# Eight stages on one core: the norms at the stage seams, an angular batch seam, and fillers in the state-space stage

## The chip, the cores and the metric

One core of a Trainium2 chip runs the whole program in one launch. The metric is the device time of that launch in microseconds. Its engines are TensorE (PE, with its weight loads PEld), VectorE (DVE), ScalarE (ACT), GpSimd (POOL) and SyncE (SP), which issues the DMAs; each works through its own instructions in order, and they meet at semaphores.

## What is computed

Eight sublayers act in turn on x of shape (8, 512, 256), float32. Each is wrapped in the same way (the "sandwich"): layernorm in front, layernorm behind, residual sum.

```
for k in range(8):
    y = sublayer_k(layernorm(x))
    x = x + layernorm(y)          # layernorm without gain and bias, eps 1e-5
```

The sublayers are: 0 windowed attention, 1 a GELU MLP with ternary weights, 2 a state-space layer (selective scan with a causal convolution and a gate), 3 channel mixing (a gate r, squared ReLU), 4 causal attention by distance, 5 channel mixing again with other weights, 6 angular attention (keys and queries of one angle a head, a running sum over positions), 7 an MLP whose outputs go through five leaky integrate-and-fire steps. Batches are independent of each other in all of them.

## The kernel before

x stays in SBUF through the whole program: `g.x`, 32 tiles of 128 rows by 256, four tiles (`TT`) to a batch, eight batches (`NB`). `build` runs the eight stages one after the other; each is a function with one block of five engine programs, and between two blocks stands a barrier: no engine begins the next stage before all have ended this one. In a stage the eight batches go through a software pipeline, mostly the first and last batches written out and a loop between them. Order within an engine is the order written in its program. SP loads the weights of stage k+1 at the beginning of stage k (`look_ahead`) into one of two arenas, so weights are there when a stage begins.

The norm in front is `NormIn`, called `a` in each stage. `a.vector` is `statistics` (four `bn_stats`, L105, four `bn_aggr`, L108, one addition of eps, L110) and `normalise` (it waits for GpSimd's `rstd`, then four `tensor_scalar`, L118). `a.gpsimd` is the power -1/2 (L123). `a.tensor` transposes the four tiles on PE (L130), `a.scalar` copies them to `xnT` (L137). Some stages have lines of their own for the last two steps (L1474 in the state-space stage, L1777 in the mixing stages).

The norm behind is `NormOut`, called `z`, for the stage's output `o`: `z.vector` is `statistics` (L171, L174, L176) and `normalise` (L182, into `y`), `z.gpsimd` is `invert` (the power, L191) and `add` (four additions into x, L198). `z.free` waits until the adds of the batch before are done. The semaphore `added` counts them. `gpsimd_start` (L206) is GpSimd's first instruction in a stage.

At the end of every stage the last batch's output is evacuated (`add_bias` L324, `take_output` L769, ScalarE copies L1440, L2068 and L2474, `gate` L1713) and then `z.vector` and `z.gpsimd` run for batch NB - 1. At the beginning of every stage VectorE sets constants and runs `a.vector(eng, 0, first=True)`; PE's first instruction is the transposition of batch 0. In the GELU stage VectorE then makes the ternary weights (`limits`, `make_ternary`); in the mixing stages it normalises batch 1 and makes the mixing products (`mix`, L1705), which PE multiplies by W_r (L1821); in the spiking stage PE goes on to its first products (L1006).

The state-space stage has a part in each batch in which step sizes are spread over the partitions: `spread_steps` (L1500) waits for ScalarE's and VectorE's two parts of the step sizes and runs four products, of which ScalarE takes a copy (L1412) and an exponential (L1413) each; the third and fourth write the banks of the first and second. Behind it stand two input projections (`rows`, L1464), the sums inside the chunks (L1554), two more projections and the sums between the chunks (L1570), which VectorE adds up (L1248).

The angular stage has eight steps n a batch (four tiles, two halves): PE's `values` (L2514), VectorE's `key_values` (L2365, by the keys' cosines and sines), ScalarE's rounding `round_parts` (L2470), GpSimd's `rest_of_rounded` (L2430), PE's `running_sum` (L2537, L2540), VectorE's `weigh` (L2375), GpSimd's `add` (L2436). `denominators` (PE L2523, then seven steps on VectorE, L2382 to L2388) give the queries' weights. Behind them PE turns the heads and projects them (`turn_heads` L2549, `project` L2559), and ScalarE copies the output (L2474). At the end of a batch PE waits for the last output copy, and VectorE runs the output norm before the next batch's first `key_values`.

## Time and profile before

| | |
|---|---|
| median of three runs | 2545.87 us (2538.13 to 2546.44) |
| the profiled execution | 2543.3 us, of which 2541.6 are the span from first to last instruction |
| busy in the span | PE 2171.1 us (85%), DVE 1726.6 (68%), ACT 1057.4 (42%), POOL 957.6 (38%) |
| mean granted TensorE clock | 0.922 of full |
| stage lengths | 0: 246.6 (with loading), 1: 186.7, 2: 738.1, 3: 113.4, 4: 414.3, 5: 113.2, 6: 465.6, 7: 263.7 us |

Times are microseconds from the span's start. A row of the timeline gives an instruction's start, its time, engine, line, operation, what it writes and reads, how many were merged (x4), and in brackets how long the engine had been idle before it and whose end released it. Instructions of an engine overlap a little, so that the sum of such rows can exceed the time between them. A PE product of float32 shows as two records. The granted clock is a share of 2.4 GHz; it has two levels, 1.0 and 0.5 (1.2 GHz).

### The profile page before, as it was taken

How to read it: one execution, taken by the hardware profiler on the slowest of the kernel's cores; microseconds unless marked ns; L12 is line 12 of the kernel's file. 1: busy time of each engine (PE TensorE's matmuls, PEld its weight loads, DVE VectorE, ACT ScalarE, POOL GpSimd, SP SyncE). 2: the span in 40 equal slices, each digit the busy share in tenths (PEclk: the TensorE clock that was granted, in tenths of full speed). 3: DMA queues.
4: the chain of work that ended last, by engine and by line, in shares of the span. 5: the costliest groups of instructions: out<-in, count | busy, mean ns of one | idle time of the engine just before them, and what ended most of it. 6: DMA issues, size and time to landing. Idle time of an engine off the chain costs nothing. (4 is left out here: it accounts for less than half of the span.)

```text
span 2541.6 us, 54954 instructions
## 1 busy us (share of the span) xinstructions
PE 2171.1 (85%) x20802; PEld 1484.4 (58%) x20802; DVE 1726.6 (68%) x3759; ACT 1057.4 (42%) x1655; POOL 957.6 (38%) x845
## 2 busy tenths in 40 slices
PE   6997786888988988896969999959789999979995
PEld 4776775455655655565734454436566666656663
DVE  3665676577866777676857878759555555554887
ACT  3443553334233333433437667645233333323331
POOL 0212122445634545562312323223366655550111
PEclk9997897888988888898989999979799999999998
DMA  3001000000000000000000000010000000000000
GB/s 126 1 0 37 13 0 13 2 2 3 3 2 2 3 3 2 3 2 21 1 13 1 0 0 0 1 37 1 34 1 0 0 0 0 0 1 9 17 17 25
DMA packets 21606, 24.95 MB, mean 10 GB/s; under 512 B 3648, under 2 KB 20032, under 8 KB 21184
## 3 DMA queue, kind: packets, MB, share of 16 engines
q1 hardware_dynamic: 21440, 22.50, 2.7%
q8 instruction: 133, 2.18, 0.3%
q14 instruction: 33, 0.27, 0.0%
HBM read 18.30 MB, written 4.19 MB: 9 GB/s over the span
## 5 line engine op out<-in xcount | busy, mean ns | idle before, releaser
L191 POOL TENSOR_TENSOR l_out_rs<-l_out_ve,minus_half 128x4 f32<-128x4 f32 x64 | 67.6, 1056 | 624.2 <-DVE l_out_ve L176 624.2
L1937 DVE TENSOR_SCALAR l_wts<-l_psS,l_k_norm 128x384 f32<-128x384 f32 (+3 forms) x512 | 242.8, 543 | 69.5 <-PE l_psS L2187 69.0
L1464 PE MATMUL l_psT<-l_xnT,arena 128*128 128x512 f32 x512 | 265.4, 672 | 2.2 <-ACT l_dA L1413 2.2
L123 POOL TENSOR_TENSOR l_in_rs<-l_in_ve,minus_half 128x4 f32<-128x4 f32 x64 | 72.8, 1138 | 323.5 <-DVE l_in_ve L110 323.5
L1464 PEld LDWEIGHTS l_psT<-l_xnT,arena 128*128 128x128 f32 x512 | 106.8, 217 | 129.5 <-issue 117.1
L2430 POOL TENSOR_TENSOR l_kv_lo<-l_kv,l_kv_hi 128x1024 fp32r<-128x1024 f32 x64 | 151.8, 2381 | 51.3 <-ACT l_kv_hi L2470 51.3
L2076 ACT ACTIVATE l_wts<-l_wts,l_decay 128x1280 f32<-128x1280 f32 x128 | 166.2, 1359 | 6.8 <-DVE l_wts L1937 6.8
L171 DVE BATCH_NORM_STATS2 l_out_st<-l_o 128x6 f32<-128x256 f32 x192 | 69.4, 413 | 136.1 <-ACT l_o L2474 105.4
L198 POOL TENSOR_TENSOR x<-x,l_out_y 128x256 f32 (+1 forms) x192 | 144.0, 779 | 32.1 <-DVE l_out_y L182 32.1
L1517 PEld LDWEIGHTS l_psL<-l_Ct,l_Bt 64*64 64x64 f32 x6144 | 108.4, 145 | 62.7 <-issue 58.3
L2470 ACT CAST l_kv_hi<-l_kv 128x1024 fp32r<-128x1024 f32 x64 | 67.0, 1047 | 181.8 <-DVE l_kv L2365 181.0
L1517 PE MATMUL l_psL<-l_Ct,l_Bt 64*64 64x32 f32 x6144 | 116.3, 229 | 30.7 <-issue 18.2
L2001 POOL TENSOR_SCALAR_AFFINE_SELECT l_wts<-l_wts 128x512 f32<-128x512 f32 (+1 forms) x96 | 72.9, 789 | 184.4 <-ACT l_wts L2076 184.4
L1337 POOL TENSOR_TENSOR l_Bt<-l_Bt,l_tot 128x512 f32<-128x512 f32 x80 | 116.9, 1479 | 29.2 <-PE l_psL L1517 28.7
L118 DVE TENSOR_SCALAR l_xn<-x,l_in_mv,l_in_rs 128x256 f32 (+1 forms) x224 | 101.4, 515 | 37.4 <-POOL l_in_rs L123 36.8
L1006 PE MATMUL l_psH<-l_xnT,arena 128*128 128x512 f32 x256 | 120.2, 602 | 1.2 <-ACT l_xnT L137 1.2
L1014 PE MATMUL l_psO<-arena,l_h 128*128 128x256 f32 x512 | 118.3, 379 | 0.0
L2184 PE MATMUL l_psS<-l_q,l_kz 32*128 32x512 f32 (+3 forms) x1024 | 96.7, 469 | 24.0 <-DVE l_wts L1937 24.0
L2559 PE MATMUL l_psC<-arena,l_headsT 128*128 128x256 f32 x512 | 114.5, 379 | 0.0
L1014 PEld LDWEIGHTS l_psO<-arena,l_h 128*128 128x128 f32 x512 | 96.5, 190 | 30.5 <-issue 19.8
L2559 PEld LDWEIGHTS l_psC<-arena,l_headsT 128*128 128x128 f32 x512 | 95.4, 190 | 11.9
L130 PE MATMUL l_psT<-ident,l_xn 128*128 128x128 f32 x320 | 48.1, 300 | 62.1 <-DVE l_xn L118 54.9
(311 smaller groups left out, 5350.8 us busy)
## 6 DMA issues: line engine op xcount, KB each, us to landing
x<-x_dram SPq DMA_DIRECT2D x8, 512.0 KB, 7.3
arena<-l_W_dram SPq DMA_DIRECT2D x4, 1024.0 KB, 8.4
out_dram<-x SPq DMA_DIRECT2D x8, 512.0 KB, 2.9
arena<-l_W_in_dram SPq DMA_DIRECT2D x1, 2056.0 KB, 7.7
arena<-l_W_V_dram SPq DMA_DIRECT2D x1, 1024.0 KB, 5.3
arena<-l_W_O_dram SPq DMA_DIRECT2D x1, 1024.0 KB, 7.5
arena<-l_Wq_dram SPq DMA_DIRECT2D x2, 256.0 KB, 3.6
arena<-l_Wk_dram SPq DMA_DIRECT2D x2, 256.0 KB, 3.9
```

The costliest lines, as they stand in the source:

```text
L118: ve.tensor_scalar(self.xn[:, t:t + 1, :], self.x_tile(n, t), self.mv[:, t, 0:1], self.rs[:, t:t + 1], ALU.subtract, ALU.mult).then_inc(se ...
L198: self.nc.gpsimd.tensor_tensor(xt, xt, self.y[:, t:t + 1, :], ALU.add).then_inc(self.added, 1)
L1006: mm = nc.tensor.matmul(psH[f % HB][:, :], W1[:, c, f * P:(f + 1) * P], xnT[:, c, 1:T + 1], start=c == 0, stop=c == EC - 1)
L1014: mm = nc.tensor.matmul(half_bank(t), h[:, f, t * P:(t + 1) * P], W2[:, f, :], start=f == 0 and t % 2 == 0, stop=f == FT - 1, skip_group_c ...
L1337: gp.tensor_tensor(b, b, t[:, :, :, 1:2].to_broadcast([P, 2, T // (2 * m), m]), ALU.mult).then_inc(b_ready, 1)
L1464: mm = te.matmul(ps[:, :], w["W_in"][:, c, cols:cols + P], xnT[:, c, 1:T + 1], start=c == 0, stop=c == EC - 1)
L1517: mm = te.matmul(psL[2 * k + b][hf * DS:(hf + 1) * DS, at:at + 32], Bt[r, p, t:t + DS], late, start=True, stop=True, skip_group_check=True)
L1937: ins = ve.tensor_scalar(wts[:, f, 4 * par + k, cols(t)], psS[n % RING][:, T_COL[t][0] - first:T_COL[t][0] - first + T_COL[t][1]], k_norm[ ...
L2076: sc.activation(v, v, ACT.Exp, scale=decay[:, h:h + 1]).then_inc(exp_ready, 1)
L2184: mm = te.matmul(ps, lhs[slot, f, t * P:(t + 1) * P], q[slot, f, 0:n], start=t == REGIONS[j][0], stop=False, skip_group_check=True)
L2430: nc.gpsimd.tensor_tensor(kv_lo[t % 3][:, half, :, :], kv[n % 2][:, :, :], kv_hi[t % 3][:, half, :, :].bitcast(F32), ALU.subtract).then_in ...
L2559: mm = nc.tensor.matmul(psC[t][:, 0:E], headsT[:, t % 2, k, :], W_O[:, k, :], start=k == 0, stop=k == 7)
```

## The change

`NormIn` and `NormOut` no longer belong to one stage alone. Their row buffers (`xn`, the output `o`, the statistics) come from two lasting sets, `rows[0]` and `rows[1]`, used in turn, and their semaphores live on into the next stage. A class `Stage` joins neighbours: `g.last` is the output norm of the stage in front, `g.next` the input norm of the stage behind.

- `ahead_vector`: near the end of every stage but the last, VectorE runs the statistics and normalisation of the next stage's batch 0. It stands in front of the last evacuation (`add_bias`, `take_output`, `gate`) where VectorE does that, and in front of the wait for ScalarE's copies elsewhere. GpSimd's `end_gpsimd` does its power.
- `begin_vector`, `begin_gpsimd`: at the beginning of every stage but the first, where batch 0's norm stood, the output norm of the old stage's last batch now runs (`finish_vector`, `finish_gpsimd`), in place on `o`.
- `statistics` of any other batch than 0 waits until all adds of the old stage are done.
- In the angular stage `values`, `key_values`, `round_parts`, `rest_of_rounded` of step 0 and the denominators of batch i+1 move into batch i: on PE `values` in front of `turn_heads(i, 3)` and the denominators in front of `project(i, 3)`; on VectorE both in front of batch i's output norm; on ScalarE the rounding in front of the last output copy; on GpSimd the rest in front of batch i's adds. PE's waits at the end of a batch are gone, with finer ones in their place.
- In the state-space stage `keep_busy` issues products whose result nobody reads: three at the beginning of `spread_steps` and two before its third and fourth product.

```diff
     def statistics(self, eng, n):
...
-        if self.loading and not (isinstance(n, int) and n == 0):
-            eng.wait_ge(self.g.x_loaded, 16 * (NB - 1))
+        if not (isinstance(n, int) and n == 0):
+            if self.g.last is None:
+                eng.wait_ge(self.g.x_loaded, 16 * (NB - 1))
+            else:
+                eng.wait_ge(self.g.last.added, NB * TT + TT)
...
+    def finish_vector(self, eng):
+        def source(t):
+            return self.o[:, t, :]
+        self.y = self.o
+        self.statistics(eng, NB - 1, source, None, 0)
+        self.normalise(eng, NB - 1, source)
+    def finish_gpsimd(self, eng):
+        self.y = self.o
+        self.gpsimd(eng, NB - 1)
...
+class Stage(Common):
+    def begin_vector(self, eng):
+        if self.last is None:
+            self.into.vector(eng, 0, first=True)
+        else:
+            self.last.finish_vector(eng)
+    def ahead_vector(self, eng):
+        if self.next is not None:
+            self.next.vector(eng, 0, first=True)
+    def end_gpsimd(self, eng):
+        if self.next is None:
+            self.out.gpsimd(eng, NB - 1)
+        else:
+            self.next.gpsimd(eng, 0)
...
# rwkv_mix, vector (the other stages alike)
-            a.vector(eng, 0, first=True)
+            g.begin_vector(eng)
...
             all_batches(eng, body)
+            g.ahead_vector(eng)
             gate(NB - 1)
-            z.vector(eng, NB - 1, source, gated_ready, 0)
+            g.end_vector(eng, source, gated_ready, 0)
...
# state_space, tensor
+            def keep_busy(count):
+                for _ in range(count):
+                    te.matmul(psY[0][:, :], w["W_in"][:, 0, 0:P], w["W_in"][:, 0, 0:512], start=True, stop=True)
             def spread_steps(n):
+                keep_busy(3)
                 eng.wait_ge(dt_hi, n + 1)
                 eng.wait_ge(dt_lo, n + 1)
                 for p in range(NPAIR):
+                    if p >= 2:
+                        keep_busy(2)
...
# angular_attention, vector
+            def first_values(n):
+                eng.wait_ge(trig_ready, n * 2 + 2)
+                key_values(n, 0)
+                denominators(n)
...
+                if more:
+                    first_values(i + 1)
+                if more:
+                    z.vector(eng, i, lambda t: o[:, t, :], o_ready, TT)
...
# angular_attention, tensor
-                for t in range(TT):
-                    if t + 1 < TT:
-                        turn_heads(i, t + 1)
-                    project(i, t)
-                eng.wait_ge(headsT_ready, i * N + N)
-                eng.wait_ge(o_ready, i * TT + TT)
+                turn_heads(i, 1)
+                project(i, 0)
+                turn_heads(i, 2)
+                project(i, 1)
+                if more:
+                    values(i + 1, 0)
+                turn_heads(i, 3)
+                project(i, 2)
+                if more:
+                    denominators(i + 1)
+                project(i, 3)
```

## Rows read from the trace of the kernel before

**Rows 1.** Windows over the seven seams, sum: busy (records) of each engine.

```profile
sum 118.99, PE 15.42 PEld 13.48 DVE 80.85 ACT 19.40 POOL 38.99; mean PE 2.20 PEld 1.93 DVE 11.55 ACT 2.77 POOL 5.57
```

**Rows 2.** Timeline, end of the windowed stage and the next stage's first instruction.

```profile
239.24 0.69 DVE L324 TENSOR_TENSOR l_o<-l_psT,arena 128x512 f32<-128x512 f32 x1 [1.76 <-PE l_psT L589]
...
243.00 2.19 DVE L182 TENSOR_SCALAR l_out_y<-l_o,l_out_mv,l_out_rs 128x256 f32<-128x256 f32 x4 [1.13 <-POOL l_out_rs L191]
243.49 2.96 POOL L198 TENSOR_TENSOR x<-x,l_out_y 128x256 f32<-128x256 f32 x4 [0.53 <-DVE l_out_y L182]
...
246.76 0.10 POOL L206 MEMSET l_out_y<- 128x1 f32 x1 [0.31 <-POOLq L223]
```

**Rows 3.** Timeline of DVE, last evacuation of the GELU and first mixing stage.

```profile
425.40 1.29 DVE L769 TENSOR_TENSOR l_o<-l_psO,arena 128x512 f32<-128x512 f32 x2 [1.67 <-PE l_psO L868]
...
1276.37 0.69 DVE L1713 TENSOR_TENSOR l_gated<-l_psO,l_r 128x512 f32<-128x512 f32 x1 [1.35 <-POOL x L198]
1277.56 0.69 DVE L1713 TENSOR_TENSOR l_gated<-l_psO,l_r 128x512 f32<-128x512 f32 x1 [0.50 <-PE l_psO L1810]
```

**Rows 4.** Timeline of PE, beginning of the state-space and the spiking stage.

```profile
440.38 1.94 PE L1474 MATMUL l_psT<-ident,l_xn 128*128 128x128 f32 x8 [15.02 <-DVE l_xn L118]
...
2281.80 1.94 PE L130 MATMUL l_psT<-ident,l_xn 128*128 128x128 f32 x8 [9.91 <-DVE l_xn L118]
2284.90 7.72 PE L1006 MATMUL l_psH<-l_xnT,arena 128*128 128x512 f32 x12 [1.16 <-ACT l_xnT L137]
```

**Rows 5.** Timeline, beginning of the first mixing stage.

```profile
1174.72 1.38 DVE L118 TENSOR_SCALAR l_xn<-x,l_in_mv,l_in_rs 128x256 f32<-128x256 f32 x4 [1.13 <-POOL l_in_rs L123]
...
1176.29 1.41 DVE L105 BATCH_NORM_STATS2 l_in_st<-x 128x6 f32<-128x256 f32 x4
...
1179.31 1.38 DVE L118 TENSOR_SCALAR l_xn<-x,l_in_mv,l_in_rs 128x256 f32<-128x256 f32 x4 [1.12 <-POOL l_in_rs L123]
...
1180.60 1.41 DVE L1705 SCALAR_TENSOR_TENSOR l_xr<-l_xnT,l_past_r,l_share_r 128x512 f32<-128x512 f32 x2
...
1182.53 1.06 PE L1821 MATMUL l_psR<-arena,l_xr 128*128 128x256 f32 x2
```

**Rows 6.** Timeline of DVE, angular stage, first batch.

```profile
1835.77 0.21 DVE L2382 TENSOR_TENSOR l_d<-l_psQ,l_trig 128x64 f32<-128x64 f32 x1
...
1839.91 1.29 DVE L2365 TENSOR_TENSOR l_kv<-l_psV,l_trig 128x512 f32<-128x512 f32 x2 [0.19 <-DVE l_sin_q L2388]
```

**Rows 7.** Timelines of PE, DVE and POOL, angular stage, a batch of the loop.

```profile
1995.01 1.96 PE L2514 MATMUL l_psV<-arena,l_xnT 128*128 128x512 f32 x4 [0.89 <-ACT l_o L2474]
1996.80 2.31 PE L2523 MATMUL l_psQ<-l_trig,arena 128*128 128x32 f32 x20
...
1998.73 1.27 DVE L2365 TENSOR_TENSOR l_kv<-l_psV,l_trig 128x512 f32<-128x512 f32 x2
...
2003.63 2.27 DVE L2385 TENSOR_SCALAR l_d<-l_d 128x64 f32<-128x64 f32 x1
...
2007.19 1.29 DVE L2365 TENSOR_TENSOR l_kv<-l_psV,l_trig 128x512 f32<-128x512 f32 x2 [0.19 <-DVE l_sin_q L2388]
...
2009.64 4.70 POOL L2430 TENSOR_TENSOR l_kv_lo<-l_kv,l_kv_hi 128x1024 fp32r<-128x1024 f32 x2 [3.80 <-ACT l_kv_hi L2470]
```

**Rows 8.** Timelines of PE and DVE, state-space stage, spreading of the step sizes.

```profile
803.01 1.21 PE L1500 MATMUL l_psT<-l_dt_parts,l_onehot_r 128*128 128x512 f32 x2 [3.28 <-DVE l_dt_parts L1178]
806.48 0.79 PE L1500 MATMUL l_psT<-l_dt_parts,l_onehot_r 128*128 128x512 f32 x1 [2.25 <-ACT l_dA L1413]
...
808.61 5.17 PE L1464 MATMUL l_psT<-l_xnT,arena 128*128 128x512 f32 x8 [0.28 <-ACT l_dA L1413]
...
815.74 3.70 PE L1464 MATMUL l_psT<-l_xnT,arena 128*128 128x512 f32 x8
...
821.34 1.29 DVE L1248 TENSOR_TENSOR l_skip<-l_psY,l_skip 128x512 f32<-128x512 f32 x2 [2.44 <-PE l_psY L1570]
```

**Rows 9.** Window over that stretch: busy PE, PEld, DVE, ACT, POOL, then granted clock.

```profile
801.40:811.60 10.20, 5.79 (x8) 2.51 (x9) 6.86 (x10) 5.75 (x9) 4.97 (x4) 0.50 0.01 2
```

## What I expect of the change, before its result

> **What bounds the kernel now.** I read the windows by stage first (PE is the busiest engine in all eight), then the windows over the seven places where one stage ends and the next begins, then the timeline there, engine by engine, and last the timeline inside the two stages that the change reorders. At a seam PE does nothing that counts: from the last product of one stage to the first that computes in the next there are 119.0 us in all over seven seams, of which PE is busy in 15.4 [rows 1], with transposes. Two chains fill a seam. The tail: the last batch's output is evacuated, its statistics go through VectorE, the power through GpSimd, four normalisations through VectorE, four adds through GpSimd, and only then does the barrier open; in the first seam from 239.93 (239.24 + 0.69) to 246.45, 6.5 us [rows 2]. The head: the new stage's batch 0 takes the same steps on the input side before PE has anything to transpose. The reader is to see that both work on rows of x that are ready long before (head) or that nobody needs soon (tail).
>
> **The tail.** The change puts the last batch's output norm behind the barrier. Removed from the path: 6.5 us at each of the first six seams, 39.0 together, if the engine that was ready at 239.93 is still the last one. The barrier itself stays, 0.3 us from the last add's end to the next stage's first instruction at 246.76 [rows 2].
>
> **The norm that is moved ahead.** Its VectorE work now stands in the old stage, in front of the last evacuation in VectorE's order. One such norm lasts 4.4 us, from 1176.29 to the end of the normalisation at 1180.69 [rows 5]; GpSimd's power is part of it, and GpSimd gets to it when its own adds are done. In the GELU stage VectorE stood idle only 1.67 us before the last evacuation [rows 3], so that the evacuation, and the barrier behind it, come 4.4 - 1.7 = 2.7 us later. In each mixing stage VectorE is free 1.35 us before 1276.37, at 1275.02 [rows 3]; the norm ends at 1279.4, the two gate products take 1.3, and the end goes from 1278.25 to 1280.7, 2.4 us. In the windowed, state-space, distance and angular stages VectorE waits longer than that for the last products of PE or the copies of ScalarE, so I cost the norm at nothing; without that cover it is up to 4.4 each.
>
> **The head, seam by seam.** PE finds the normalised rows ready and transposes at once.
> State-space stage: PE waited for the first normalised tile until 440.38 [rows 4]. Such a tile comes 3.5 us after its norm begins (1176.29 to 1179.31, and some 0.4 for the tile) [rows 5], and the constants are ready when the norm begins: 3.5 gained. VectorE does the old batch's output norm meanwhile, 5.2 us (4.4, with a normalisation of 2.19 for 1.38 [rows 2, 5]), and has it done when the step sizes need it.
> Distance stage: the same pattern, 3.5.
> GELU stage: the first product waits for the ternary weights on VectorE, and VectorE has a norm in front of them either way; I take 0.5, between 0 and 1.
> Mixing stages (two): here a wait takes the place. Batch 1's statistics must now see all adds of the old stage. VectorE begins its first norm at the stage's start, normalises from 1174.72, the adds of such a norm end 3.45 us after its normalisation begins (246.45 - 243.00) [rows 2], so at 1178.2, and batch 1's norm starts there, not at 1176.29: 1.9 to 2.0 us later. Behind it in VectorE's order stand the mixing products of batch 0 (1180.60), for which PE waits (1182.53) [rows 5]. So minus 2.0 at each of the two.
> Angular stage: 3.5 from the rows, and in the first batch the seven denominator steps leave the place between the second and third product of keys and values, 4.1 us from 1835.77 to 1839.91 [rows 6]; batch 1's norm, with its new wait, comes in front of the first product and costs about 1.3 of it back. 3.5 + 2.8 = 6.3.
> Spiking stage: PE stood idle for 9.91 us [rows 4]; what is left is the copy, the barrier and the issue, about 1.0, so 8.9 with the tail included. The first products there ran 7.72 us for twelve records, where eight take 3.70 at the full clock [rows 4, 8], 5.55 for twelve: 2.2 us of half clock. With PE waiting 1 us and not 9.9 I take 2.0 of these; nothing excludes 0.
>
> Seams: 7.0 (GELU) + 7.3 (6.5 - 2.7 + 3.5, state-space) + 4.5 + 4.5 (6.5 - 2.0, mixing) + 7.6 (6.5 - 2.4 + 3.5, distance) + 10.4 (6.5 - 2.4 + 6.3, angular) + 10.9 (8.9 + 2.0, spiking) = 52.2 us. At the six others PE still waits for several microseconds; I count no gain in clock there.
>
> A GpSimd add now runs beside the next stage's first VectorE work. In the trace a step on 64 elements, which takes 0.22 us in the first batch [rows 6], lasts 2.27 us [rows 7] where a GpSimd subtraction of 2.35 is under way. The Trainium skill (SBUF — State Buffer, section Who interferes with whom) says that a VectorE instruction with two inputs in SBUF, or in a two-port mode, and a GpSimd instruction exclude each other for a whole instruction; the trace agrees. By that rule the VectorE instruction next in line could be held for one add, 0.74, at each seam, and the sum would be 5 us less, the time 2475; in five seams that instruction waits for something else anyway, so I leave it out.
>
> **Angular stage, seven inner seams.** The first values and denominators of batch i+1 go in front of batch i's last projection. Before: PE's last projection ends at 1994.12 (1995.01 - 0.89), GpSimd starts the third rounding rest at 2009.64, 15.5 us later, and from there runs without a gap to the end of the batch [rows 7]. In between VectorE had batch i's output norm (first product at 1998.73), then the denominators, held by GpSimd, up to 2007.19. After: PE does 1.96 of values and 2.31 of denominators earlier [rows 7], so its last projection ends 4.2 later. Behind that the output norm still holds VectorE for about 4.9, now in front of the second product; product 1.29, 1.16 to the rounding rest's start (2009.64 - 2008.48), 2.35 for the second rest [rows 7]: the third starts 9.7 after the projection. 15.5 - 9.7 - 4.2 = 1.6 a batch, seven times 11.2. Ends: 3 a batch if PE's 4.2 were hidden half; minus 1 if PE falls behind GpSimd later in the batch.
>
> **State-space fillers.** Seven products without use stand in the spreading of the step sizes, before the first, third and fourth of its four products. A product of 512 columns takes 0.92 at the full clock (3.70 for four, two records each) [rows 8]. PE waited 3.28 us before the first and 2.25 before the third [rows 8]: 3 fillers are 2.8, 2 are 1.85, both hidden. Before the fourth it waited some 0.3 (807.27 to 808.61 holds it and the next wait), so this one comes up to a microsecond later, but the input projection behind it had to wait for ScalarE until 808.61 in any case. What is bought: from 801.40 to 811.60 the granted clock was 0.50 (1.2 GHz), after the long wait [rows 9], and the four input products from 808.61 took 5.17 where the next four took 3.70 [rows 8]. VectorE waits for PE behind them (2.44 idle before the sum at 821.34), so 1.5 a batch goes on: seven times 10.5. In the eighth call, at the stage's start, nothing. Ends: plus 2 a batch; if the clock falls all the same, a filler costs 1.85, the groups 5.5, 3.7 and 3.7 against waits of 3.28, 2.25 and 0.3, and a batch loses 7.1.
>
> **Sum.** 52.2 + 11.2 + 10.5 = 73.9 off the profiled execution's 2543.3: 2469. That execution lies 2.6 below the median of three runs (2545.87); I say 2470.
>
> **Rivals.**
> (a) The fillers don't hold the clock. For it: three waits of the same stage lower it and only this place is filled; against it: little more than half a microsecond of idle would be left in each wait. No gain gives 2480; with the exposed price, 7 x 7.1 more, 2530.
> (b) The angular reorder gives nothing, since PE's 4.2 and the norm behind the last projection eat it: 2481; with 1 lost a batch, 2488. For it: the 1.6 is a difference of large terms.
> (c) The seams don't do what they say: VectorE, with the old norm and the wait for the adds in front of it, holds the head of every stage, not only of the mixing ones. Then the heads of the other seams (0.5 + 3.5 + 3.5 + 6.3, and some 5 in the spiking stage) go: 2489. Against it: in four of them PE's first work needs only ScalarE.
> (d) Slower: the fillers run at half clock and their cover goes. Seven times 1.85 is 13 us in each of eight calls, 104 in all, against 63.4 from the rest: 2584 if all is exposed. It decides at 7.9 us exposed a call; today's waits (5.8) would leave 7.2, so part of the cover must go as well.
>
> **How the numbers follow.** The forecast's own case, 2456 to 2484, has 0.62; (a) 0.15, mostly near 2480 to 2495; (b) 0.11; (c) 0.08; (d) 0.02; 0.02 for the rest. About 0.3% (7.6 us) is what a measurement of this kernel can tell from no change. All cases but (d) and the far end of (a) lie below 2538: faster 0.95, same 0.02, slower 0.03. The range from 2454 to 2498 takes in the better ends of the reorder and the fillers, and the near parts of (a), (b) and (c).
>
> **What would show it.** After: no POOL add between a stage's last evacuation and the barrier; the evacuation in the GELU and mixing stages some 2.5 us behind PE's last product; PE's transposes within 0.5 us of the state-space, distance and spiking starts (or of their constants); VectorE in the mixing stages idle before batch 1's statistics, released by a GpSimd add; the granted clock at full across the spreading; an angular batch some 1.6 us shorter. The prediction is wrong if the clock still falls in the spreading, if the angular batch is no shorter, or if another engine is last at the barrier.

## The result, and the profile after

The changed kernel takes 2433.94 us (median of four, 2430.07 to 2436.64) beside 2543.16 for the kernel before (four runs, 2538.13 to 2546.44): a ratio of 0.958, 95% interval 0.9565 to 0.9594. The forecast was 2470 with a range of 2454 to 2498, so the sign was right and the gain was under-forecast by 36 us; the time lies below the range. The profiled execution took 2432.34 us.

The windows by stage of the changed kernel (length, busy time of each engine, mean granted clock, DMA):

```profile
0.00:237.30 237.30, 211.23 (x3072) 158.71 (x3072) 134.06 (x398) 97.72 (x201) 36.71 (x49) 0.95 0.11 34
237.30:420.00 182.70, 144.71 (x834) 128.30 (x834) 133.44 (x314) 101.42 (x155) 48.18 (x49) 0.89 0.05 17
420.00:1101.00 681.00, 625.78 (x10416) 412.03 (x10416) 514.67 (x926) 260.48 (x425) 368.55 (x274) 0.96 0.01 3
1101.00:1212.40 111.40, 94.40 (x384) 68.36 (x384) 93.55 (x260) 54.67 (x97) 40.65 (x49) 0.95 0.04 12
1212.40:1619.10 406.70, 358.50 (x3168) 194.75 (x3168) 309.94 (x740) 255.50 (x321) 112.47 (x145) 0.96 0.01 2
1619.10:1730.30 111.20, 94.50 (x384) 68.69 (x384) 93.34 (x260) 54.67 (x97) 40.63 (x49) 0.94 0.07 22
1730.30:2173.60 443.30, 411.95 (x1824) 299.31 (x1824) 240.50 (x524) 146.56 (x215) 269.66 (x177) 0.97 0.02 5
2173.60:2430.60 257.00, 227.95 (x832) 152.34 (x832) 194.34 (x337) 86.40 (x144) 42.44 (x53) 0.95 0.05 16
```

Against the stage lengths of the kernel before, and beside what the steps of the sum give each stage (its head, its tail and its inner part):

| stage | before | after | change | by the sum |
|---|---|---|---|---|
| 0 windowed | 246.6 | 237.3 | -9.3 | -6.5 |
| 1 GELU | 186.7 | 182.7 | -4.0 | -4.3 |
| 2 state-space | 738.1 | 681.0 | **-57.1** | **-20.5** |
| 3 mixing | 113.4 | 111.4 | -2.0 | -2.1 |
| 4 distance | 414.3 | 406.7 | -7.6 | -10.0 |
| 5 mixing | 113.2 | 111.2 | -2.0 | -2.1 |
| 6 angular | 465.6 | 443.3 | -22.3 | -23.1 |
| 7 spiking | 263.7 | 257.0 | -6.7 | -5.3 |

One stage holds the whole miss. The windowed stage begins with loading, and its 9.3 can't be read as the gain of the seam: in the other kernels below, its length lies between 232.8 and 240.6 with the new seam, and is 238.9 in the one with the old seam.

**A mixing stage's end and beginning**, timelines of PE and DVE, then of POOL and DVE:

```profile
1205.35 3.72 PE L1876 MATMUL l_psO<-arena,l_k_act 128*128 128x256 f32 x16 [1.35 <-ACT l_k_act L1860]
1209.50 1.38 DVE L119 TENSOR_SCALAR xn<-x,in_mv,in_rs 128x256 f32<-128x256 f32 x4 [1.13 <-POOL in_rs L124]
1210.79 1.28 DVE L1777 TENSOR_TENSOR o<-l_psO,l_r 128x512 f32<-128x512 f32 x2
```

```profile
1104.74 2.96 POOL L212 TENSOR_TENSOR x<-x,o 128x256 f32<-128x256 f32 x4 [0.53 <-DVE o L196]
1106.36 0.68 DVE L1803 TENSOR_SCALAR l_past_r<-arena 128x2 f32<-128x2 f32 x1
1107.80 1.41 DVE L106 BATCH_NORM_STATS2 in_st<-x 128x6 f32<-128x256 f32 x4 [0.69 <-POOL x L212]
1112.12 1.41 DVE L1769 SCALAR_TENSOR_TENSOR l_xr<-l_xnT,l_past_r,l_share_r 128x512 f32<-128x512 f32 x2
```

At the end, the next stage's norm stands between PE's last product (ended 1209.07) and the gate products (ended 1212.07): 3.0 us behind PE, where it was 0.7 (from the end of the row below, 1277.53, to 1278.25 [rows 3]). Kernel before, timeline of PE:

```profile
1273.81 3.72 PE L1810 MATMUL l_psO<-arena,l_k_act 128*128 128x256 f32 x16 [1.35 <-ACT l_k_act L1794]
```

At the beginning, batch 1's statistics wait for the add, and the mixing product starts 11.1 us into the stage instead of 9.2 [rows 5]. Both costs are the sizes that the sum gave them (2.4 and 2.0).

**The state-space stage.** A pass of PE's loop over the batches (its period, below) takes 81.9 us in the middle of the stage, where it took 88.7 to 90.8. The edge of that loop is where the output products of one pass (`l_psT<-arena,l_gate`) end and the next pass begins, with the first of six levels of 64 products (`l_psL<-l_Ct,l_Bt`, 128 records a level). PE at the edge, before and after; the bracket is the idle time in front:

```profile
829.76 7.07 PE L1628 MATMUL l_psT<-arena,l_gate 128*128 128x256 f32 x32
839.79 2.47 PE L1517 MATMUL l_psL<-l_Ct,l_Bt 64*64 64x32 f32 x84 [2.96 <-issue]
```

```profile
795.22 1.03 PE L1692 MATMUL l_psT<-arena,l_gate 128*128 128x256 f32 x4
796.44 1.84 PE L1581 MATMUL l_psL<-l_Ct,l_Bt 64*64 64x32 f32 x113 [0.20 <-issue]
799.31 0.43 PE L1581 MATMUL l_psL<-l_Ct,l_Bt 64*64 64x32 f32 x15 [1.02 <-issue]
```

Before, PE stood still for 2.3 to 3.2 us in front of the first product of every pass, and no engine released it ("issue"). After, it begins at once, does 113 recorded products and stands still for about 1 us there. The change edits nothing at this edge. The spreading itself looks as forecast (changed kernel, timeline of PE):

```profile
760.88 2.84 PE L1555 MATMUL l_psY<-arena 128*128 128x512 f32 x6
764.13 0.72 PE L1564 MATMUL l_psT<-l_dt_parts,l_onehot_r 128*128 128x512 f32 x2 [0.40 <-DVE l_dt_parts L1233]
764.69 1.88 PE L1555 MATMUL l_psY<-arena 128*128 128x512 f32 x4
767.30 0.50 PE L1564 MATMUL l_psT<-l_dt_parts,l_onehot_r 128*128 128x512 f32 x1 [0.73 <-ACT l_dA L1469]
769.59 3.60 PE L1520 MATMUL l_psT<-l_xnT,arena 128*128 128x512 f32 x8
```

The fillers take 2.84 and 1.88, the two waits shrink to 0.40 and 0.73, and the four input products take 3.60 for 5.17 [rows 8]. The granted clock stays at full there and behind the loop's edge, where the kernel before had 0.50; windows of the changed kernel, then of the kernel before:

```profile
758.00:774.00 16.00, 14.87 (x201) 8.11 (x202) 9.81 (x17) 8.56 (x14) 5.02 (x4) 1.00 0.01 2
796.30:806.50 10.20, 9.04 (x267) 6.16 (x268) 9.44 (x20) 5.61 (x8) 4.65 (x4) 1.00 0.01 3
```

```profile
838.90:849.10 10.20, 9.11 (x134) 5.86 (x135) 7.02 (x15) 3.02 (x5) 3.08 (x3) 0.50 0.02 3
```

### The profile page after: what moved, and what is told of

It is laid out like the page before. It is cut to its first block and busy times, and to the rows that moved or that the text cites. A ratio compares the mean times of both kernels' runs of the same rounds, so it can differ in the third digit from the quotient of the medians.

```text
span 2430.6 us, 55136 instructions
## 1 busy us (share of the span) xinstructions
PE 2169.0 (89%) x20914; PEld 1482.5 (61%) x20914; DVE 1713.8 (71%) x3759; ACT 1057.4 (44%) x1655; POOL 959.3 (39%) x845
## 5 line engine op out<-in xcount | busy, mean ns | idle before, releaser
L205 POOL TENSOR_TENSOR out_rs<-out_ve,minus_half 128x4 f32<-128x4 f32 x64 | 70.4, 1100 | 483.2 <-DVE out_ve L190 483.2
L1520 PE MATMUL l_psT<-l_xnT,arena 128*128 128x512 f32 x512 | 234.3, 606 | 0.0
L124 POOL TENSOR_TENSOR in_rs<-in_ve,minus_half 128x4 f32<-128x4 f32 x64 | 72.9, 1139 | 289.3 <-DVE in_ve L111 289.1
L1520 PEld LDWEIGHTS l_psT<-l_xnT,arena 128*128 128x128 f32 x512 | 95.3, 192 | 107.2 <-issue 93.9
L212 POOL TENSOR_TENSOR x<-x,l_out_y 128x256 f32 (+1 forms) x172 | 129.2, 780 | 29.4 <-DVE l_out_y L196 29.4
L1581 PEld LDWEIGHTS l_psL<-l_Ct,l_Bt 64*64 64x64 f32 x6144 | 101.8, 136 | 54.2 <-issue 49.9
L1581 PE MATMUL l_psL<-l_Ct,l_Bt 64*64 64x32 f32 x6144 | 109.7, 222 | 22.9 <-issue 10.5
L119 DVE TENSOR_SCALAR xn<-x,in_mv,in_rs 128x256 f32 (+1 forms) x224 | 101.4, 516 | 39.8 <-POOL in_rs L124 39.2
L2251 PE MATMUL l_psS<-l_q,l_kz 32*128 32x512 f32 (+3 forms) x1024 | 98.0, 474 | 23.1 <-DVE l_wts L2003 23.1
L196 DVE TENSOR_SCALAR l_out_y<-o,out_mv,out_rs 128x256 f32<-128x256 f32 x172 | 88.4, 576 | 31.1 <-POOL out_rs L205 31.1
L185 DVE BATCH_NORM_STATS2 out_st<-o 128x6 f32<-128x256 f32 x256 | 89.5, 412 | 15.5 <-PEq L2365 13.0
```

The lines of the kernel that those rows point to most:

```text
L119: ve.tensor_scalar(self.xn[:, t:t + 1, :], self.x_tile(n, t), self.mv[:, t, 0:1], self.rs[:, t:t + 1], ALU.subtract, ALU.mult).then_inc(se ...
L212: self.nc.gpsimd.tensor_tensor(xt, xt, self.y[:, t:t + 1, :], ALU.add).then_inc(self.added, 1)
L1520: mm = te.matmul(ps[:, :], w["W_in"][:, c, cols:cols + P], xnT[:, c, 1:T + 1], start=c == 0, stop=c == EC - 1)
L1581: mm = te.matmul(psL[2 * k + b][hf * DS:(hf + 1) * DS, at:at + 32], Bt[r, p, t:t + DS], late, start=True, stop=True, skip_group_check=True)
L2251: mm = te.matmul(ps, lhs[slot, f, t * P:(t + 1) * P], q[slot, f, 0:n], start=t == REGIONS[j][0], stop=False, skip_group_check=True)
```

## Experiments on the state-space stage: the fillers, or where they lie

Two theories stood for the 37 us. One: the fillers hold the clock, and that is worth far more than 1.5 us a batch. Two: seven more products in front of the loop (batch 0 is spread there too) move the loop's first instruction, and with it the stall at the edge.

**No fillers** (all else as changed), and **the kernel before with the fillers alone**.

```diff
             def spread_steps(n):
-                keep_busy(3)
...
-                    if p >= 2:
-                        keep_busy(2)
```

> The changed kernel without its seven filler products in the spreading of the state-space stage; all else stays. In the changed kernel that stage takes 681.0 us, 57.1 less than before, where my sum had 20.5; the eight seams' and the angular stage's parts came out near the sum (everything outside this stage: 53.9 less, sum 53.4). Theory F (fillers alone make the difference): the batch period goes from 81.9 back to some 88.8 us, the stage to about 738.1 less its seam parts of 10, 728, and the whole to some 2434 + 47 = 2481. Theory S (something else that the change did to the stage, a shift of code or buffers, shortened the batch): the period stays below 85, and the whole stays under 2460.

> The kernel before with the seven filler products and nothing else of the change. Theory F: the batch period goes from 88.8 to about 82 us and the whole from 2543 to about 2543 - 47 = 2496. Theory S: the batch loses only about the 1.5 us that the forecast gave it, the whole is near 2530.

2478.67 and 2495.10 us. Theory F holds for both: the period is 89.3 without fillers (mean of six; the expectations below say 89.4) and 82.3 with them alone. So the code in `keep_busy` makes the whole surplus, and the rest of the change is worth 64 us (2543.16 - 2478.67; 62 beside 2540.91, the kernel before in the same rounds), as the sum had it (63.4).

**Fillers of 8 columns; fillers in front of the loop only; fillers in the loop only.**

```diff
# 8 columns
-  te.matmul(psY[0][:, :], w["W_in"][:, 0, 0:P], w["W_in"][:, 0, 0:512], ...)
+  te.matmul(psY[0][:, 0:8], w["W_in"][:, 0, 0:P], w["W_in"][:, 0, 0:8], ...)
# in front of the loop only
-                keep_busy(3)
+                if isinstance(n, int) and n == 0:
+                    keep_busy(7)
...
-                    if p >= 2:
-                        keep_busy(2)
# in the loop only
-                keep_busy(3)
+                if not (isinstance(n, int) and n == 0):
+                    keep_busy(3)
...
-                    if p >= 2:
+                    if p >= 2 and not (isinstance(n, int) and n == 0):
```

> The changed kernel with the same number of filler products at the same places, each of 8 columns and not of 512: the instructions stay, the work nearly goes. Inside theory F two causes are to be told apart. Theory C (the clock): what counts is that TensorE is busy during the spreading; with 8 columns the granted clock falls there as before and the period is back near 88 us, the whole near 2480. Theory I (place of the instructions): the 2.2 to 3.2 us in which TensorE stood still at the loop's edge before, released by nothing that the trace shows, go away because the loop holds seven more products and lies elsewhere; then this kernel also has no such gap, and its period lies between 82 and 85 us, the whole between 2440 and 2460.

> The changed kernel with seven fillers in the spreading of batch 0 alone, in front of the loop, none in the loop: the loop's code lies further on by seven products, as in the changed kernel, but nothing is filled in it. Theory C: as without fillers, period near 88.8, whole near 2481. Theory I in the form that the loop's place alone decides: the gap at the loop's edge is gone or stands elsewhere, and the whole lies at 2440 to 2465.

> The changed kernel with the seven fillers in the spreading of the loop's batches, but none in batch 0's spreading in front of the loop: the loop's first instruction lies where it lies without fillers, and the filling is whole. What the runs so far show: without fillers (period 89.4 us, mean of six) TensorE stands still for 2.5 to 3.2 us in front of the loop's first product in every batch; with seven fillers in front of the loop alone (period 84.8) it doesn't, and stands still for 0.8 to 1.3 us 109 to 113 recorded products later. Theory P (the place of the loop's first instruction decides the stall, the filling decides the clock, and the two add up): the stall of about 3 us is back, the period is 89.4 - 2.8 = 86.6 us (2.8 = 84.8 - 81.9 - 0.1), the whole 2434 + 7 x 4.7 = 2467. Theory L (the longer loop body does it): the stall stays away, the period is 82, the whole 2434.

| kernel | loop moved by | filled in the loop | median us | stage | period | PE stands still at the edge | clock |
|---|---|---|---|---|---|---|---|
| no fillers | 0 | no | 2478.67 | 730.7 | 89.3 | 2.5 to 3.2 | 0.87 |
| in the loop only | 0 | yes | 2468.81 | 711.1 | 87.0 | 2.6 to 3.3 | 0.92 |
| in front only | 7 products | no | 2455.28 | 704.6 | 84.8 | 0.8 to 1.3, 113 recorded products later | 0.91 |
| 8 columns | 7 products | hardly | 2447.24 | 697.1 | 83.8 | 0.5 to 1.1, as above | 0.91 |
| changed | 7 products | yes | 2433.94 | 681.0 | 81.9 | 0.9 to 1.3, as above | 0.96 |

Stage, period and clock are those of one profiled execution each. There, moving the loop alone takes 26.1 us off the stage, filling alone 19.6, both together 49.7; in the medians of the whole it is 23.4, 9.9 and 44.7. So products that run once, in front of the loop, and whose result nobody reads, bring 23 us. The 2467 expected of the loop-only kernel was met within 2 us. Filling is worth 2.3 us a batch without the move (89.3 - 87.0) and 2.9 with it (84.8 - 81.9) by the periods, 1.4 and 3.0 by the medians (a seventh of 9.9 and of 2455.28 - 2433.94): with the move the two agree, without it the size is uncertain.

The granted clock shows why both edits count. Without fillers it falls to 0.50 three times in each of six passes: some 3 to 5 us behind the edge for 6.8 to 10.2 us, some 37 to 41 us behind it for 3.4, and in the spreading for 6.8 to 10.2, 20.5 us a pass in all. With the loop moved alone (in front only), the first fall is gone in four passes of six and lasts 3.4 in the other two; with the loop filled alone, the last one is gone in all six; with both (changed), 3.4 us a pass are left.

**Moving the loop by 64 and by 32 small products**, with no fillers:

```diff
             def spread_steps(n):
-                keep_busy(3)
+                if isinstance(n, int) and n == 0:
+                    for _ in range(64):      # or 32
+                        te.matmul(psY[0][0:64, 0:8], w["W_in"][0:64, 0, 0:64],
+                                  w["W_in"][0:64, 0, 0:8], start=True, stop=True)
...
-                    if p >= 2:
-                        keep_busy(2)
```

> The changed kernel without fillers, and with 64 small products (64 rows by 64 by 8 columns) in front of the loop, in batch 0's spreading. Seven products moved the stall by 113 recorded products, 226 instructions with their weight loads; seven products are themselves 28 instructions (each has two weight loads and two multiplies), 254 together. Theory P with blocks: the place counts in blocks of about 256 instructions, and 64 products are 256: the stall is back in front of the loop's first product, period 89.4, whole 2479 plus at most 4 for the products. The Trainium skill (Runtime: NRT & Kernel Launch, section Instruction fetch mechanics) gives blocks of 256 instructions. Theory Q (any products in front of the loop help, by distance or by what they do to batch 0): the stall stays away and the whole is near 2455.

> The same with 32 small products, 128 instructions. Theory P with blocks: TensorE gets through about 126 instructions, some 62 recorded products, about 1 us, and then stands still for 2.9 - 1.0 = about 1.9 us; period between those of 84.8 and 89.4, near 87; whole 2460 to 2472. Theory Q: as with seven fillers in front of the loop, 2455.

With 64 the stall is back at the first product, the period is 89.2, the time 2482.37. With 32 it stands 64 recorded products into the first level (1.6 to 2.6 us), the period is 87.4, the time 2475.67, some 4 above the range expected. The edge in the kernels moved by 64, by 32 and by 7 products, each in a timeline of PE:

```profile
818.62 4.48 PE L1687 MATMUL l_psT<-arena,l_gate 128*128 128x256 f32 x20
825.97 2.29 PE L1576 MATMUL l_psL<-l_Ct,l_Bt 64*64 64x32 f32 x80 [2.86 <-issue]
```

```profile
737.03 1.14 PE L1576 MATMUL l_psL<-l_Ct,l_Bt 64*64 64x32 f32 x64
739.89 1.68 PE L1576 MATMUL l_psL<-l_Ct,l_Bt 64*64 64x32 f32 x64 [1.73 <-issue]
```

```profile
812.38 1.91 PE L1580 MATMUL l_psL<-l_Ct,l_Bt 64*64 64x32 f32 x113
815.56 0.65 PE L1580 MATMUL l_psL<-l_Ct,l_Bt 64*64 64x32 f32 x15 [1.27 <-issue]
```

In each, PE is at its next product about 2.9 to 3.2 us after the edge (825.97 - 823.10; 739.89 - 737.03; 815.56 - 812.38). What differs is how much of the level it got done before. That is what one would see if the next piece of the program arrived some 3 us after the edge, and the pieces began every 256 instructions: the place moves with the number of instructions in front of the loop and comes back with 64 products of four instructions each.

The trace has the pieces themselves: the DMA queue for instructions (q8) moves packets of 16384 bytes. In the kernel before, one is under way in the stall of 836.83 to 839.79 (windows; the last figure is GB/s), and it has landed by 838.54:

```profile
836.83:837.40 0.57, 0.00 (x1) 0.00 (x0) 0.57 (x1) 0.53 (x1) 0.00 (x0) 1.00 0.00 0
837.40:838.60 1.20, 0.00 (x0) 0.00 (x0) 0.21 (x1) 1.18 (x2) 0.00 (x0) 1.00 0.06 14
838.60:839.79 1.19, 0.00 (x0) 0.00 (x1) 0.00 (x0) 1.18 (x3) 0.00 (x0) 0.63 0.00 0
```

PE goes on 1.25 us later. In the changed kernel one has landed by 798.04, and PE goes on 1.27 us later, at 799.31. The same holds for all 78 passes of the thirteen kernels in which this stage has its loop: wherever the stall at the edge stands, it ends 1.2 to 1.8 us after such a packet has landed. It is a wait for instructions.

**The loop written out**, without and with fillers:

```diff
# state_space, tensor
-            each_batch(eng, body)
+            for i in range(NB):
+                body(i, i < NB - 1)
```

> The changed kernel without fillers, with TensorE's loop over the batches of the state-space stage written out eight times, so that TensorE takes no backward branch there. Theory P (the stall is the wait for instructions behind the branch): no stall in front of a batch's first product nor 113 products later, period at most 84.8 - 1.0 = 83.8 us, whole about 2455 - 7 = 2448 or less. Theory D (the stall is a wait for data, which the shifted place only moved): the stall of some 3 us, or one of 1 us inside the first level, stays; whole 2455 to 2479.

> The changed kernel, fillers and all, with TensorE's loop of the state-space stage written out. In the changed kernel 0.9 to 1.3 us of standing still are left in every batch, 113 recorded products behind the loop's beginning. If those are on the path: 2434 - 6 x 1.1 = 2427. Rival, from the written-out loop without fillers, which took 86.2 us a batch against 84.8 of the shifted loop though it stood still less (the granted clock fell there 19 us into every second batch): nothing gained or up to 1.4 a batch lost, 2434 to 2444.

With no branch there is no stall at the edge, neither at the first product nor later, which again speaks for the instruction supply and against data. The times are 2455.57 and 2447.82. Without fillers that is 23 us better than the loop in its bad place (no fillers, 2478.67) and no better than the loop in its good place (in front only, 2455.28); with fillers it is 14 us worse than the changed kernel. Writing out took the last microsecond of stall away and brought other waits, so these runs don't show what that microsecond was worth. The written-out kernel with fillers, timeline of PE:

```profile
738.26 2.40 PE L1581 MATMUL l_psL<-l_Ct,l_Bt 64*64 64x32 f32 x128 [2.12 <-DVE l_SD L1280]
```

In the stage as a whole PE waits 12.7 us, six times, for that line of VectorE, for which it hardly waits in the changed kernel: it comes earlier and waits longer. The clock of the stage is 0.93 for 0.96; it falls once more, some 20 us into the batch, in four of six batches. That this wait brings the fall is likely from their order, but not shown. PE also still waits for instructions inside the batch: five waits of up to 1.7 us (6.6 in all), each of which ends 1.3 to 1.5 us after a packet has landed.

**One more filler**, in front of the transpositions of the next batch, where PE waits 0.77 us and near which the clock still falls once a batch:

```diff
                         if more:
+                            keep_busy(1)
                             turn_rows(i + 1)
```

> The changed kernel with one more filler product in each state-space batch, in front of the transpositions of the next batch's rows, where TensorE waits 0.77 us. In the changed kernel the granted clock falls to 0.50 once a batch, some 33 us into it, behind this wait and one of 1.16 us before it. Theory C (filling a wait holds the clock, as in the spreading): the fall goes or gets rarer and a batch loses 0.31 x 3.4 = 1.0 us (0.31 is what a microsecond at half clock cost in the period, over the runs so far), the whole 2427. Rival: the filler is exposed by 0.92 - 0.77 and the clock falls as before, 2434 to 2436.

2431.85 us (2427.71 to 2435.21): the wait is gone, the fall stays where it was (33 us into the batch, 3.4 us long), four of six periods are 81.6 to 81.7, and two are longer, with one more fall behind the edge. No gain that can be told from none. Filling this wait didn't hold the clock.

## Experiments on the seams and the angular stage

**Angular order as before**, the rest as changed (the stage's loop bodies of the kernel before, with the new `begin_` and `end_` calls).

> The changed kernel with the angular stage's order inside a batch as before (first values, denominators and output norm at the batch's beginning), the seam parts and the fillers as changed. My sum gave the reorder 1.6 us in each of seven inner seams and 2.8 in the first batch, 14.0 together: the whole goes from 2434 to 2448, the stage from 443.3 to 457, the period from 54.4 (mean of six) to 55.8. Rival (b) of the prediction, the reorder gives nothing: 2434 to 2437.

2444.79 us, 10.9 more; the stage takes 456.1 for 443.3, 12.8 more, and its period is 55.8 for 53.8 to 56.0 (mean 54.4). Its window:

```profile
1729.80:2185.90 456.10, 411.31 (x1824) 297.42 (x1824) 255.30 (x524) 147.32 (x215) 269.43 (x177) 0.98 0.01 5
```

The reorder is worth what the sum gave it within 1 to 3 us; 1.4 a batch for 1.6.

**The wait for the old adds**: gone for batches 1 and 2, whose rows those adds don't touch; then gone except in the state-space stage.

```diff
             if self.g.last is None:
                 eng.wait_ge(self.g.x_loaded, 16 * (NB - 1))
-            else:
+            elif not (isinstance(n, int) and n < NB - 1):
                 eng.wait_ge(self.g.last.added, NB * TT + TT)
# kept in the state-space stage
+            elif self.strict or not (isinstance(n, int) and n < NB - 1):
...
+            g.into.strict = k == 2
```

> The changed kernel in which the statistics of a batch written out by number wait for the old stage's adds only if it is the last batch, whose rows those adds write; batches 1 and 2 have other rows. My sum gave that wait 2.0 us at each mixing stage and 1.3 at the angular stage: the whole 2434 - 5.3 = 2429. Rival: something else behind VectorE's first norm holds the mixing products, and the wait costs nothing: 2434.

> The changed kernel with the wait for the old stage's adds kept in the state-space stage and for each last batch, gone for the first batches of the other stages. With the wait gone everywhere the distance stage took 403.7 us for 406.6, each mixing stage 110.8 for 111.4, the angular stage 443.0 for 443.4, but the state-space stage 686.4 for 680.9. Theory W (the wait was the 2.4 us that the distance stage fell short of my sum, and the state-space stage's loss comes from its batch 1 being normalised earlier): 2434 - 2.9 - 1.2 - 0.4 = 2429.5, with the state-space stage at 681. Rival: the state-space stage differs by as much from execution to execution, whatever stands in it; then its profiled length here says nothing, and the whole lies at 2429 to 2434.

Gone everywhere: 2433.27 us (2424.91 to 2441.65), the same as the changed kernel. Kept in the state-space stage: 2426.20 (2424.34 to 2435.30), ratio to before 0.9552 (0.9531 to 0.9574). That is the lowest of all and 7.7 below the changed kernel's median, though the intervals overlap. That the wait helps in the state-space stage isn't shown by its 686.4 us without and 680.4 with it: the kernel with the old angular order, in which nothing of that stage is edited, has 684.4, where the changed kernel has 681.0. With the loop written out as well it was 2446.99 beside 2447.82:

> Both of the last two edits: if each is worth what the sum says, 2434 - 6.6 - 5.3 = 2422, faster than the changed kernel by 0.5%. If the written-out loop gives nothing, as without the wait alone, 2429.

State-space, first mixing and distance stage, wait gone everywhere, then kept in the state-space stage:

```profile
419.90:1106.30 686.40, 632.98 (x10416) 415.50 (x10416) 513.66 (x926) 261.05 (x425) 369.27 (x274) 0.95 0.01 3
1106.30:1217.20 110.90, 94.61 (x384) 68.73 (x384) 93.40 (x260) 54.73 (x97) 40.64 (x49) 0.95 0.04 12
1217.20:1620.90 403.70, 354.63 (x3168) 192.10 (x3168) 309.77 (x740) 255.65 (x321) 112.63 (x145) 0.97 0.01 2
```

```profile
419.30:1099.70 680.40, 625.05 (x10416) 411.85 (x10416) 516.32 (x926) 260.45 (x425) 368.71 (x274) 0.96 0.01 3
1099.70:1210.50 110.80, 94.43 (x384) 68.61 (x384) 93.44 (x260) 54.67 (x97) 40.62 (x49) 0.95 0.04 12
1210.50:1614.00 403.50, 354.42 (x3168) 192.00 (x3168) 309.74 (x740) 255.51 (x321) 112.44 (x145) 0.97 0.01 2
```

A mixing stage gets only 0.6 shorter: without the wait, VectorE's statistics start 0.6 us earlier, behind the old output norm, which is the second thing in front of them. The distance stage gets 3 us shorter, and the wait can't be why: in the changed kernel its batch 1 statistics begin at 1240.22, and the last old add ended at 1221.66. What differs is TensorE's clock, in the 30 us from 10.6 us into the stage, changed kernel, then the wait kept in the state-space stage only:

```profile
1223.00:1253.00 30.00, 23.93 (x141) 13.07 (x140) 19.25 (x47) 13.19 (x20) 3.29 (x4) 0.83 0.00 1
```

```profile
1221.10:1251.10 30.00, 23.07 (x157) 12.54 (x156) 19.50 (x48) 14.64 (x23) 3.30 (x4) 0.94 0.00 1
```

All three kernels without the wait in this stage and the mixing stage before it have 403.4 to 403.7, the eleven others with the new seam 405.7 to 406.9; the clock in these 30 us is 0.94 in all three and 0.81 to 0.83 in all eleven. So the edit brings the 3 us, and the clock goes with it. Why the falls come so isn't settled.

## Why the prediction was wrong, point by point

**The fillers: the step that failed.** The prediction bought one stretch, "1.5 a batch goes on: seven times 10.5", from the half clock between 801.40 and 811.60 [rows 8, 9]. The fillers are worth 7.1 a batch (49.7 / 7; 6.4 by the medians), in two terms. The larger was put at nothing, without a reason: "In the eighth call, at the stage's start, nothing." That call's seven products stand in front of the loop and move its first instruction by 28 instructions, so that 113 recorded products of the first level run while the next instructions come. That is 26.1 us of the stage without fillers, 23.4 of the whole. The stall it shortens was in the trace before, 2.96 us at 839.79 and the like in each of the loop's passes, released by nothing, with the clock at 0.50 for 6.8 to 10.2 us behind it. I had read the spreading closely and this edge not at all, and so named no rival for it. The other term, the filling itself, was under-sized where the loop is moved: 2.9 to 3.0 a batch for 1.5. I had priced the four input products alone (5.17 - 3.70); what the rest is made of these runs don't separate.

Rival (a) fell as I weighed it: the clock is held in the spreading, in every pass. Rival (d), exposed fillers at half clock, didn't come near: the waits left are 0.40 and 0.73.

**The tail and the seams: right.** No GpSimd add stands between the last evacuation and the barrier. Without the fillers the rest of the change came to 2478.67, where 63.4 off the profile gives 2480. The delays of the evacuation (2.4 forecast, 2.3 measured) and of the mixing products (2.0 and 1.9) are as sized; but of the latter only 0.6 is the wait for the adds, the rest the old norm in front of it. In the state-space stage the seams gave 7.4 (738.1 - 730.7) for 10.0.

**The distance stage: 2.4 too much.** Its head came as forecast (transpositions 2.85 us into the stage instead of 6.49). Part of the gain is likely given back by the clock, 0.83 over the 30 us above, where the kernel before had 0.87 as far into the stage (1295.45 to 1325.45): the three kernels with 0.94 there gain 10.6 to 10.9, for 10.0 in the sum. I had counted no gain in clock at the seams; there can be a loss.

**The port lock, left out.** A step on two elements (L1803) lasts 0.68 us while a GpSimd add is under way, where it took 0.16 before (L1739 there). This agrees with the rule of the Trainium skill (SBUF — State Buffer, section Who interferes with whom) on a VectorE instruction in a two-port mode; that this step runs in one, no row shows. In the changed kernel its half microsecond is hidden, since VectorE waits another 0.69 us for the adds behind it; the whole shows no 5 us from it.

**The angular stage: right**, 22.3 for 23.1, of which the reorder is 12.8 for 14.0 (10.9 in the medians).

**The range** was built from the terms that I had. A term for moved code was missing in it, of either sign: two places of one loop differ by 23 us (2478.67 - 2455.28), and a low end of 2454 - 23 = 2431 would have held the time.

## What to carry to other kernels

An idle row of TensorE whose releaser is "issue" and which comes back once a pass at the loop's edge was a wait for instructions here; look for it first, and count the instructions that an edit puts in front of the loop as a cost or gain of its own. The word alone proves nothing: in the written-out kernel without fillers, waits of 3.15 us once a batch bear it too, and they end with VectorE's step sizes (its row ends at 604.36, PE goes on at 604.46). Ask whether an instruction packet has landed just before PE goes on, and whether the stall moves when instructions are put in front. Before an edit is credited with a gain, run it with the same number of instructions and no work in them: here the kernel with fillers of 8 columns kept 31 of 45 us. Filling the waits of the spreading paid here, and filling one of 0.77 us near another fall of the clock did not, so each filling needs its own run. Taking the rest of a stall away by writing the loop out gained nothing over a well-placed loop.

## What the runs showed of the hardware

The page's table of DMA queues has a row for instructions (packets, MB); without fillers, changed, and with the loop written out without fillers:

```profile
q8 instruction: 134, 2.20, 0.4%
```

```profile
q8 instruction: 129, 2.11, 0.3%
```

```profile
q8 instruction: 118, 1.93, 0.3%
```

A packet is 16384 bytes, and writing one loop out saves 16 of them, though its code is then longer. The kernels with the stall in front of the first product have 133 to 135 packets, those with the loop moved by 7 or 32 products 127 to 130. In the closest pair it is six fewer, one for each of the six branches back (134 without fillers, 128 with them in front of the loop only). With 64 products, 256 instructions, in front of the loop there is one more (135 for 134).

A pass of this loop is some 2,580 recorded loads and products; its branch instruction itself lasts 3.3 to 3.9 us in the trace (mostly under the queued output products), where those of all other loops, with at most some 1,540 a pass, last 0.2. The Trainium skill (Runtime: NRT & Kernel Launch, section Instruction fetch mechanics) says that instructions come in blocks of 16 KiB, 256 of them, that TensorE holds 2048, and that a taken branch out of the current two blocks waits for a fetch. The trace agrees on the blocks: the packets have 16384 bytes, and the stall comes back after 256 instructions. It agrees with the 2048 as far as these loops go: the one of some 2,580 has the stall, those of some 1,540 and less have not, and none lies between. A window of two blocks doesn't fit TensorE here: the loop of some 1,540, six blocks, branches back in 0.2 us and PE goes on without a stall. The same section gives the wait as a reason why kernels prefer to be written out; here that took the stall at the edge away and gained 23 us over the loop in its bad place, but nothing over the loop in its good place, and with fillers it lost 14.
